# Attention passes of a graph network: order of the one-hots, the turned scores and the late sums

## The edit

ScalarE makes the one-hots of a step three steps ahead, not two, and copies the turned ones out two steps ahead as before, so that its copy belongs to a turn of the step before. The making is cut in two (`distances`, `one_hots`), and in the last step of a round the scores are staged between the two. TensorE turns the round's scores in that same step (`turn_round`) and no longer at the head of the next. In every step the second half of the late sums now stands in front of the spread of the tops; before, it did so in the third step of a round only. In the third step the spread is now left to the head of the next step. The buffers of the one-hots change from 12 steps each to 13 (`hot`) and 10 (`hot_h`, `hot_t`). The programs of VectorE and GpSimd are untouched. What the cut diff leaves out is the same renaming of indices in `turn` and `spread_scores`.

```diff
-    STEPS, LAG = 12, 7
+    STEPS, LAG, AHEAD, HOTS, TURNS = 12, 7, 3, 13, 10
...
         got = sb("_got", [P, STEPS, U, D + 4])
-        hot, hot_h, hot_t = sb("_hot", [P, STEPS, U, P]), sb("_hot_h", [P, STEPS, U, P], BF16), sb("_hot_t", [P, STEPS, U, P], BF16)
+        hot = sb("_hot", [P, HOTS, U, P])
+        hot_h, hot_t = sb("_hot_h", [P, TURNS, U, P], BF16), sb("_hot_t", [P, TURNS, U, P], BF16)
...
                 def send(r, k, q):
                     pe.wait_ge(s_flag, r + 1)
                     for u in range(U):
                         c = q * U + u
-                        mm = pe.matmul(results[:, c * w:(c + 1) * w], hot_h[:, k * RING + q, u, :], sent[:, k, c, :],
+                        mm = pe.matmul(results[:, c * w:(c + 1) * w], hot_h[:, (r * RING + q) % TURNS, u, :], sent[:, k, c, :],
                                        start=True, stop=True)
                     mm.then_inc(s_sent, 1)
...
-                def spread_tops(j, s, i):
-
-                    refs = refs_of_chunks(nc, m, ENG.PE, bass.ds((j - (LAG - 1)) * U, U))
-                    pe.wait_ge(s_top, i * 3 + ((s - LAG + 1) // RING + 1))
-                    after(pe, s_gap, j - LAG + 1)
+                def spread_tops(j):
+
+                    refs = refs_of_chunks(nc, m, ENG.PE, bass.ds(j * U, U))
+                    pe.wait_ge(s_top, j // RING + 1)
+                    after(pe, s_gap, j)
                     for u in range(U):
-                        mm = pe.matmul(top_spread[:, u * 3 * heads:(u + 1) * 3 * heads], hot_t[:, (s - LAG + 1) % STEPS, u, :],
+                        mm = pe.matmul(top_spread[:, u * 3 * heads:(u + 1) * 3 * heads], hot_t[:, j % TURNS, u, :],
                                        top_parts[:, :, bass.ds(refs[u], 1)], start=True, stop=True)
                     mm.then_inc(s_nx, 1)
 
-                def total(j, s, half):
-
-                    after(pe, s_acc[half], j - LAG - 2)
+                def total(j, half):
+
+                    after(pe, s_acc[half], j)
                     for u in (2 * half, 2 * half + 1):
-                        mm = pe.matmul(product(u), hot[:, (s - LAG - 2) % STEPS, u, :],
-                                       weighted[:, (s - LAG) % 2, u, :, :].rearrange("p h c -> p (h c)"), start=True, stop=True)
+                        mm = pe.matmul(product(u), hot[:, j % HOTS, u, :],
+                                       weighted[:, j % 2, u, :, :].rearrange("p h c -> p (h c)"), start=True, stop=True)
                     mm.then_inc(s_sum[half], 1)
 
+                def turn_round(r):
+                    after(pe, s_top, r)
+                    apart(pe, s_st, r + 1)
+                    pe.transpose(scores_t[:, 0:P], value[:, :, :].rearrange("p g h -> p (g h)"), m.ident[:, :])
+                    pe.transpose(scores_t[:, P:2 * P], last[:, :, :].rearrange("p g h -> p (g h)"), m.ident[:, :]
+                                 ).then_inc(s_st_tr, 1)
+
                 def body(j, s, i):
-                    q, r, k = s % RING, i * 3 + (s // RING - 1), (s // RING - 1) % 3
-                    rounding, totalling = live(r, NR), live(j - LAG - 2)
-                    if q == 0 and rounding:
-                        after(pe, s_top, r)
-                        apart(pe, s_st, r + 1)
-                        pe.transpose(scores_t[:, 0:P], value[:, :, :].rearrange("p g h -> p (g h)"), m.ident[:, :])
-                        pe.transpose(scores_t[:, P:2 * P], last[:, :, :].rearrange("p g h -> p (g h)"), m.ident[:, :]
-                                     ).then_inc(s_st_tr, 1)
+                    q, r = s % RING, j // RING - 1
+                    rounding, done = live(r, NR), j - LAG - 2
                     if q in (1, 2) and rounding:
-                        send(r, k, 2 * q - 2)
-                        send(r, k, 2 * q - 1)
+                        send(r, r % 3, 2 * q - 2)
+                        send(r, r % 3, 2 * q - 1)
                     if within(j + 1):
-                        spread_scores(j + 1, s + 1)
-                    if totalling:
-                        pe.wait_ge(s_wr, j - LAG - 1)
-                        total(j, s, 0)
+                        spread_scores(j + 1)
+                    if q == 3 and live(j - LAG):
+                        spread_tops(j - LAG)
+                    if live(done):
+                        pe.wait_ge(s_wr, done + 1)
+                        total(done, 0)
                     if q == 0 and rounding:
                         apart(pe, s_run, r + 1)
                         pe.transpose(scores_back, run[:, :], m.ident[0:rows, 0:rows]).then_inc(s_back, 1)
-                    if within(j + 2):
-                        turn(j + 2, s + 2)
-                    if q == 2 and totalling:
-                        total(j, s, 1)
-                    if live(j - LAG + 1):
-                        spread_tops(j, s, i)
-                    if q != 2 and totalling:
-                        total(j, s, 1)
-                turn(0, 0)
-                turn(1, 1)
-                spread_scores(0, 0)
+                    if q == 3 and within(j):
+                        turn_round(j // RING)
+                    if within(j + AHEAD):
+                        turn(j + AHEAD)
+                    if live(done):
+                        total(done, 1)
+                    if q != 2 and live(j - LAG + 1):
+                        spread_tops(j - LAG + 1)
+                for j in range(AHEAD):
+                    turn(j)
+                spread_scores(0)
                 in_steps(NG, STEPS, LAG + 2, body)
 
             @block.scalar
             def _(act):
-                def copy(j, s):
+                def copy(j):
                     act.wait_ge(s_tr, j + 1)
-                    after(act, s_nx, j - STEPS + 1)
-                    act.copy(hot_t[:, s % STEPS, :, :], turned(s % 2).rearrange("p (u e) -> p u e", u=U)).then_inc(s_trc, 1)
-
-                def stage_one_hot(j, s):
-                    after(act, s_sum[1], j - STEPS + 1)
-                    to = hot[:, s % STEPS, :, :]
+                    after(act, s_nx, j - TURNS + 1)
+                    act.copy(hot_t[:, j % TURNS, :, :], turned(j % 2).rearrange("p (u e) -> p u e", u=U)).then_inc(s_trc, 1)
+
+                def distances(j):
+                    after(act, s_sum[1], j - HOTS + 1)
                     for u in range(U):
-                        act.activation(to[:, u, :], m.node_ramp[:, :], ACT.Abs, bias=m.dst_slot[:, bass.ds(j * U + u, 1)], scale=-1.0)
+                        act.activation(hot[:, j % HOTS, u, :], m.node_ramp[:, :], ACT.Abs,
+                                       bias=m.dst_slot[:, bass.ds(j * U + u, 1)], scale=-1.0)
+
+                def one_hots(j):
+                    to = hot[:, j % HOTS, :, :]
                     act.drain()
-                    act.activation(hot_h[:, s % STEPS, :, :], to, ACT.Relu, bias=m.ones[:, 0:1], scale=-1.0)
+                    after(act, s_sent, j - TURNS + 1)
+                    act.activation(hot_h[:, j % TURNS, :, :], to, ACT.Relu, bias=m.ones[:, 0:1], scale=-1.0)
                     act.activation(to, to, ACT.Relu, bias=m.ones[:, 0:1], scale=-1.0).then_inc(s_oh, 1)
 
                 def body(j, s, i):
-                    r = i * 3 + s // RING
-                    if within(j + 2):
-                        stage_one_hot(j + 2, s + 2)
+                    r = j // RING
+                    if within(j + AHEAD):
+                        distances(j + AHEAD)
+                    if s % RING == 3 and within(j):
+                        after(act, s_st_tr, r)
+                        act.copy(last[:, :, :], m.is_last[:, bass.ds(r * G, G)].unsqueeze(2).broadcast_to([P, G, heads]))
+                        act.wait_ge(s_used, j + 1)
+                        act.copy(value[:, :, :], score[:, s - 3:s + 1, :, :].rearrange("p s u h -> p (s u) h")).then_inc(s_st, 1)
+                    if within(j + AHEAD):
+                        one_hots(j + AHEAD)
                     if s % RING == 3 and live(r - 1, NR):
 
-                        k = (s // RING - 1) % 3
+                        k = (r - 1) % 3
                         act.wait_ge(s_top, r)
                         after(act, s_acc[1], (r - 4) * RING + RING)
                         act.activation(fade[:, k, :], fall[:, k, :], ACT.Exp).then_inc(s_fade, 1)
-                    if within(j + 2):
-                        copy(j + 2, s + 2)
-                    if s % RING == 3 and within(j):
-
-                        act.wait_ge(s_used, j + 1)
-                        after(act, s_st_tr, r)
-                        act.copy(value[:, :, :], score[:, s - 3:s + 1, :, :].rearrange("p s u h -> p (s u) h"))
-                        act.copy(last[:, :, :], m.is_last[:, bass.ds(r * G, G)].unsqueeze(2).broadcast_to([P, G, heads])
-                                 ).then_inc(s_st, 1)
+                    if within(j + AHEAD - 1):
+                        copy(j + AHEAD - 1)
```

(27 more changed lines are left out.)

## The program it belongs to

```python
def _gat_conv(x, src, dst, W, a_src, a_dst, bias, heads, ch, concat):
    n = x.shape[0]
    h = (x @ W).reshape(n, heads, ch)
    alpha_s = jnp.einsum('nhc,hc->nh', h, a_src)
    alpha_d = jnp.einsum('nhc,hc->nh', h, a_dst)
    e = jax.nn.leaky_relu(alpha_s[src] + alpha_d[dst], NEG_SLOPE)
    m = jax.ops.segment_max(e, dst, num_segments=n)
    m = jnp.where(jnp.isfinite(m), m, 0.0)
    ex = jnp.exp(e - m[dst])
    denom = jax.ops.segment_sum(ex, dst, num_segments=n)
    alpha = ex / (denom[dst] + EPS)
    out = jax.ops.segment_sum(h[src] * alpha[:, :, None], dst, num_segments=n)
...
```

## The kernel as it stood

| | |
|---|---|
| time, median of 3 runs | 9212.5 us (9209.71 to 9215.22) |
| profiled execution: time, span | 9209.38 us, 9207.9 us |
| mean granted TensorE clock, 1 is full | 0.737 |
| late sums of the first attention pass (L2050) | first start 5438.2 us, last 6547.2 us |
| late sums of the second attention pass (L2050) | first start 6719.9 us, last 7811.9 us |
| granted clock in the middle of either attention pass | 0.50 to 0.51 |
| gathers in 300 us: first attention pass, second, relation pass | 223, 226, 235 |
| busy: PE, DVE, ACT, POOL | 74%, 55%, 34%, 47% |

### One profiled run, no edit

How to read it: one execution, slowest core, us unless ns; L and a number is a source line. 1 busy time by engine, 2 the same in 40 slices (tenths; PEclk the granted TensorE clock), 3 DMA queues, 4 the chain that set the end, 5 groups by cost and what they waited for, 6 DMA issues and landing times. The chain is left out here.

```text
span 9207.9 us, 154901 instructions
## 1 busy us (share of the span) xinstructions
PE 6813.9 (74%) x40123; PEld 5186.9 (56%) x40123; DVE 5045.2 (55%) x17600; ACT 3115.5 (34%) x8262; POOL 4366.0 (47%) x4441
## 2 busy tenths in 40 slices
PE   6437777699461999999999947777467776577775
PEld 5137767577340555555555535555355555277775
DVE  5557777566655444444443356666645555644444
ACT  1024444488330000000000046666266665033332
POOL 1567777477774000000000047777177775077775
PEclk9986566799775999999999955555555555865555
DMA  3569888433101555555555422222322223211113
GB/s 107 85 163 281 279 280 279 104 88 86 28 1 35 183 186 183 183 188 182 185 185 183 161 47 53 52 51 52 36 54 53 52 52 47 114 49 52 52 53 49
DMA packets 584728, 1047.90 MB, mean 114 GB/s; under 512 B 168420, under 2 KB 413524, under 8 KB 549074
## 3 DMA queue, kind: packets, MB, share of 16 engines
q1 hardware_dynamic: 397602, 742.43, 24.8%
q0 software_dynamic: 155168, 284.37, 12.6%
q10 hardware_dynamic: 31248, 13.00, 0.8%
HBM read 851.64 MB, written 187.79 MB: 113 GB/s over the span
## 5 line engine op out<-in xcount | busy, mean ns | idle before, releaser
L1804 PE MATMUL ps_o<-hop_parts,hop_adj 128*128 128x384 bf16 x12985 | 2164.3, 327 | 227.9 <-DVEq L1838 227.9
L1804 PEld LDWEIGHTS ps_o<-hop_parts,hop_adj 128*128 128x128 bf16 x12985 | 1274.2, 98 | 1078.5 <-DVEq L1838 216.0
L1002 POOL TENSOR_TENSOR ln_l_rstd<-ln_l_var,minus_half 128x50 f32<-128x50 f32 x4 | 33.5, 8365 | 2542.9 <-DVE ln_l_var L986 2542.8
L2007 POOL DMA_INDIRECT g2p_got<-table_g,src_idx x832 | 826.3, 993 | 441.5 <-issue 218.3
L1452 POOL DMA_INDIRECT r_got<-table_r,rel_idx x832 | 812.8, 977 | 437.6 <-issue 222.7
L2007 POOL DMA_INDIRECT g1p_got<-table_g,src_idx x832 | 802.6, 965 | 387.4 <-issue 211.2
L725 POOL DMA_INDIRECT adj_dram<-t_val,t_idx x782 | 834.2, 1067 | 292.9 <-issue 251.4
L1056 POOL DMA_INDIRECT a_got<-table_vq,src_idx x832 | 810.8, 974 | 339.3 <-issue 235.5
L948 ACT COPY g1w_t<-ps_t 128x512 f32<-128x512 f32 x5 | 2.9, 586 | 2568.5 <-PE ps_t L932 2568.5
L2150 DVE TENSOR_TENSOR gat_sums<-gat_sums,ps_o 128x132 f32 (+1 forms) x1560 | 453.7, 291 | 483.6 <-issue 335.3
L1842 DVE TENSOR_REDUCE hop_total<-ps_o 128x128 f32<-128x384 f32 x265 | 147.6, 557 | 898.2 <-PE ps_o L1813 777.7
(11 more groups left out here) (508 smaller groups left out, 14077.0 us busy)
## 6 DMA issues: line engine op xcount, KB each, us to landing
hop_adj<-adj_dram SPq DMA_DIRECT2D x265, 1568.0 KB, 6.8
adj_dram<-zeros SPq DMA_DIRECT2D x53, 1568.0 KB
acc<-key_dram SPq DMA_DIRECT2D x208, 256.0 KB, 4.3
rows_dram<-a_got SPq DMA_DIRECT2D x208, 256.0 KB, 4.2
v_rows<-rows_dram SPq DMA_DIRECT2D x208, 256.0 KB
table_r<-rel_o SPq DMA_DIRECT2D x50, 512.0 KB, 2.6
a_got<-table_vq,src_idx POOLq DMA_INDIRECT x832
g1p_got<-table_g,src_idx POOLq DMA_INDIRECT x832
```

Of the source, the lines that this page charges most:

```text
L1804: last = pe.matmul(bank(at), adj[slot][:, s * P:(s + 1) * P], rows(hop, s), start=(s == 0), stop=(s == TILES - 1 and extra))
L2007: pool.indirect_dma_start(got[:, j % STEPS, u, :], None, table, bass.IndirectOffsetOnAxis(ap=m.src_idx[:, c:c + 1], axis=0)).then_inc(s_ga ...
```

## Forecast, written ahead of the run

The prediction took the late-sums loop as setting the pace, with GpSimd's gathers a close second limit. Cheaper gathers saving 62 and 33 us, less some jitter, gave about 80 us: 9132 us, range 9100 to 9185.

## Timing with the edit

New time over old: 0.9944, so faster.

The changed kernel takes 9163.1 us (median of 6 runs, 9151.3 to 9172.1) against 9213.9 us before: ratio 0.9944, interval 0.9932 to 0.9957, or about 51 us faster. The profiled execution took 9167.02 us, span 9165.5 us, granted clock 0.725; in the middle of the attention passes the clock is 0.50 as before.

A forecast was written before the change was run, and what follows sets the result against it.

The forecast's parts named there:

- the prediction's 0.6 us a step: Attention loop: giving every step the third step's order, late sums before the spread, saves about 0.6 us each.
- The forecast of 19.5 us a round: Attention passes: the loop of late sums, weights, one-hots and turns alone would fall from 21.2 to about 19.5 us.
- VectorE's wait of 2.5 us a round for the turned scores: Attention loop: the change takes most of the 2.5 us that VectorE waits once a round.
- staging and turning in the fourth step: Work the change adds to each round of the attention loop, put at under a microsecond a round.
- the price of a gather: GpSimd, attention passes: from 1.345 and 1.327 us a gather to about 1.27 and 1.29 us.
- a saving of 62 and 33 us: Cheaper gathers in first and second pass: 832 x 0.075 and 832 x 0.04 us; about 80 us after jitter.
- The forecast of the other side: TensorE's fourth-step wait for last scores costs 2 us in each of 104 rounds beyond the gain: about 9400 us; slower 0.07.

## Review

### Why the prediction was right

It named the right direction and the right mechanism, and the gain came out at 51 us (9163.1 from 9213.9 us) where 80 were forecast. The prediction said that the loop of late sums, weights, one-hots and turns paces the attention passes, that the change shortens it from 21.2 to about 19.5 us a round of four steps, and that the gathers on GpSimd then set a floor not far below.

**The cause of the measured gain is the order of the late sums.** With the second half of the late sums moved in front of the spread of the tops and nothing else, the kernel before takes 9158.1 us, the whole gain of the change. The changed kernel with that order undone takes 9228.8 us, and its steps are back at 5.4 us where the spread stands in front. In the program ScalarE can't write the next weights before these sums have read the last ones, and it makes the next distances and one-hots after that. So what TensorE does ahead of the sums lengthens each step: 5.4 us with the spread ahead, 4.77 us without. That is the prediction's 0.6 us a step.

**The loop came down, and the gathers cap it.** With one gather in four left out the kernel before takes 9209.8 us, as much as with all (ratio 0.9999), so the gathers had room. The changed kernel with the same gathers left out takes 9036.1 us, 127 us below itself with all: so much of the shorter loop the full set of gathers hides, some 40 us in the first pass and 83 us in the second. In the profile of the changed kernel the gathers go out one after the other, 231 in 300 us, and VectorE waits 21.9 and 43.5 us of 300 in the two passes for their rows, which it never did before.

**The forecast of 19.5 us a round was near, in part by luck.** With three gathers a step the changed kernel's round is 19.4 us in the second pass and 20.1 us in the first. The prediction's own parts add up to a shorter round: three steps 0.6 us shorter, and most of VectorE's wait of 2.5 us a round for the turned scores, less under 1 us for staging and turning in the fourth step, are about 3 us, not the 1.7 us from 21.2 to 19.5. The 1.9 us measured in the second pass are what three steps of 0.63 us give. VectorE's wait had cost the old loop little: the step behind a wait of 2.00 us was only 0.2 us longer than its neighbours. The added work in the fourth step was sized rightly: with three gathers a step it makes that step 0.2 us longer than the others in the second pass and 0.9 us in the first.

**The early turn and the third step ahead carry none of the gain that shows.** With the turn put back at the head of the next step the time stays (9162.3 us; the intervals leave room for some 20 us either way). With the order alone VectorE's wait for the turned scores is already down to 0.2 us in 300 in the second pass and 9.8 us in the first. How much of the hidden 127 us is owed to the early turn was not tried; that would take the order alone with three gathers a step.

**The term that was mis-sized is the price of a gather.** The prediction took 1.27 and 1.29 us for the two passes and a saving of 62 and 33 us; both passes came to 1.30 us (300 us / 231 gathers), and by the starts of the late sums they lost 34 and 18 us. Each pass went wrong for its own reason.
- In the second pass it was the idle time. The prediction took all that the profile puts down to VectorE, 29.2 and 15.2 us of 300, for slack. But each gather has a gap of 0.305 us ahead of it, held up or not. Of the 85.0 us that GpSimd was idle in the first pass, 223 gaps are 68 us, and 17 are left; of the 74.6 us in the second, 226 gaps are 69 us, and 6 are left. Without that slack a gather costs 1.27 us in the first pass, not 1.21, and 1.30 us in the second, not 1.26. The 1.27 us that went into the sum for the first pass, near the relation pass's 1.277, was thus right for the gathers as they were; the 1.29 us for the second was not.
- In the first pass it was the mean gather, 0.965 us, which the prediction took as it stood. In the changed kernel it is 0.999 us, and 1.27 us becomes 1.30. More gathers start there while VectorE multiplies the rows by their weights and are held by it: 6 of 285 before and 49 of 297 after, in 384 us each (in the second pass 38 before and after). With that multiply left out the mean falls to 0.955 us and the time to 9092.6 us, 70.5 us less. 1664 gathers at 300 / 231 less 300 / 239 us, 0.043 us, are 72 us. The same edit also shortens VectorE's program; but GpSimd had no wait for VectorE beyond its gaps before it, and the gathers' own time accounts for the whole.

The Trainium skill, in SBUF — State Buffer, section Who interferes with whom, says that a VectorE instruction with two inputs in SBUF contends with a GpSimd instruction that reads SBUF. The trace agrees: the multiply has two such inputs, and a gather reads its indices from SBUF; a gather that starts at 7107.90 us, with 0.42 us of a multiply left, takes 1.24 us and ends 0.82 us behind it. The same section reports that `tensor_tensor` did not stall a DMA in an earlier probe; for these indirect gathers the measurement decides, and here it holds up their issue.

The forecast of the other side was that TensorE would wait in the fourth step for the round's last scores, at 2 us in each of 104 rounds. A wait of that kind came, but it costs nothing. ScalarE, which stages those scores, waits for them 17.7 and 10.6 us of 300 in the two passes of the changed kernel, about 1 us a round. But the round, 20.8 us, is no longer than its 16 gathers at 1.30 us. With three gathers a step that wait is 6.2 us in the first pass, and there is none in the second.

### What to carry to other kernels

Where two limits lie close together, take a part of the work of one away and time it: a quarter of the gathers was worth nothing before the change and 127 us after, which says which limit holds and how much is hidden. Look at each pass by itself, for the two passes here missed the forecast for different reasons. Subtract a fixed gap ahead of each instruction before you call idle time slack, and don't take a mean that contention stretches for a constant when the pace changes. In a loop between engines, put the work that another engine waits for in front of work that has slack: one such swap was the whole gain of this change.

### What the runs showed of the hardware

- A gather of 128 rows by GpSimd takes 0.95 us and has a gap of 0.305 us ahead, so 1.26 us is the least pace seen in these passes (300 / 239 with no multiply beside it).
- Most gathers that start while VectorE's multiply of two SBUF tensors (128 x 512, 0.68 us) runs are held, and end about 0.83 us after the multiply. In 384 us of each pass, before and after the change, 131 of 157 such gathers started with 0.14 to 0.65 us of a multiply left, and all ended 0.81 to 0.84 us behind it. The other 26, which started in its first 0.03 or its last 0.11 us, took at most 0.96 us, and so did the 200 that had begun before it.
- The pieces of the change don't add up: the order alone takes 0.6% off, and the other two parts without it add 0.17% (interval 0.07 to 0.26%). The profile puts that loss in the first pass (1131.4 us of late sums for 1108.8), where staging the scores between the distances and the one-hots makes the fourth step 6.36 us for 5.43. No run took the staging alone away, so that this is read from the profile and not tried.
